# A graph, feed-forward and expert network in two layers: the order of steps of each engine set by a forward pass in the first layer too, and by four passes in the last stream

## The edit

The first layer's list is now given as `Work` items per engine (`first_work`: engine, duration, what it needs, lag of what it gives), and `looked_ahead` makes each engine's own order of it, from the next 14 steps of the three compute engines and 8 of SyncE. Steps that held two parts on one engine are cut in two (`gelu` and `ht_hi`, `added` and `rows_lo`, `update_a`, `update_b`, `update_c`). `looked_ahead` can now make several passes: after a pass it works out the latest start of each step, walking back from the end, and in the next pass VectorE and ScalarE take, of the steps that can begin equally early, the one with the earlier latest start. The pass whose modelled end is first is kept. The last stream makes four passes with 20 steps of TensorE and 40 of VectorE and ScalarE in view (12 each before), and takes the arrival of a window's data to lag 6.0 in place of 3.0. The arithmetic, the tiles, the buffers and GpSimd's own order are as before.

```diff
--- before.py
+++ after.py
@@ -666,7 +666,6 @@
 
     def graph():
         yield pieces
-        plan.append(("weights",))
         h = 0
         for g, tiles in enumerate(SGROUPS):
             a0, L = tiles[0], len(tiles)
@@ -699,7 +698,147 @@
     interleave(units() if fast else [], both_kinds(graph(), kinds), QB, QM)
     while picks:
         pick()
-    return plan if fast else [(step, n) for n in range(NPIECE) for step in SPLIT_STEPS.values()] + plan
+    if fast:
+        return looked_ahead(plan, first_work, FIRST_AHEAD)
+    return in_order([(step, n) for n in range(NPIECE) for step in SPLIT_STEPS.values()] + plan, first_work)
...
+def first_work(tok, _):
+
+    step, *x = tok
+    out = []
+
+    def add(engine, what, us, needs, gives=None, lag=0.0, **more):
+        out.append(Work(engine, what, us, lag, tuple(n for n in needs if n), what if gives is None else gives, **more))
+
+    if step == "edges":
+        u, = x
+        fetched = 2 * u < 10
+        for p in (2 * u, 2 * u + 1):
+            add("POOL", ("gather", p), 2.5, [p >= RU and ("edges", (p - RU) // 2)], lag=LANDING)
+        if fetched:
+            add("SP", tok, 0.9, [u and ("onehot", u + 1)], gives=("fetch", u), lag=3.0)
+        add("DVE", tok, 3.0 if fetched else 0.28, [fetched and ("fetch", u), u + 2 >= RH and ("edges", u + 2 - RH)],
+            gives=("onehot", u + 2))
+        add("PE", tok, 0.85, [("gather", 2 * u), ("gather", 2 * u + 1), u >= 2 and ("onehot", u),
...
+    elif step == "tile":
+        t, = x
+        add("PE", tok, 0.25 * len(TW[t]), [("shift", t), ("evac", TW[t][-1]), t and ("sums", t - 1)], lag=LATE)
+        add("ACT", ("sums", t), 0.55, [tok])
+    elif step == "inputs":
+        k, = x
+        add("DVE", tok, 1.95, [("sums", k), k >= 2 and ("turn_uv", k - 2)])
+    elif step == "turn_uv":
+        k, = x
+        add("PE", tok, 0.43, [("inputs", k)], lag=LATE, bank=2, frees=("uv_lo", k), known=(("product", k - 1),) if k else ())
+        add("ACT", ("uv_hi", k), 0.59, [tok, k and ("product", k - 1)])
...
+    elif step == "pick":
+        n, = x
+        if n:
+            needs = [("picked", n - 1)] + [("taken", half_of(GROUPS[g][-1])) for g in range(EARLY) if n == NPICK - 1]
+        else:
+            needs = [("edges", NJ - 1), ("evac", NW - 1), ("sums", NT - 1), ("wsum", NSUM - 1)]
+            needs += [("token", k) for h in range(NSUM, len(HALVES)) for k in HALVES[h]]
+        add("DVE", tok, 2.6, needs, gives=("part", n))
+        if n < NPICK - 1:
+            add("PE", tok, 0.1, [("part", n)], gives=("picked", n), lag=0.4)
...
-    for step, *x in plan:
+    for step, *x in plan["PE"]:
...
-        elif step == "weights":
-            on.wait_ge(S.w_lo, len(pieces))
...
         elif step == "product":
             k, = x
             bank = 4 + k % 2
+            on.wait_ge(S.w_lo, len(pieces))
             on.wait_ge(S.uv_lo, k + 1)
...
                 on.wait_ge(S.ht_lo, q - 1)
             a.activation(b.TF[:, q % 2, 0:n], PB[bank][:, 0:n], ACT.Gelu_apprx_tanh,
                          bias=b.fb1[:, m:m + 1]).then_inc(S.gelu, 1)
+        elif step == "ht_hi":
+            h, m = x
+            n, q = P * len(HALVES[h]), 8 * h + m
             on.wait_ge(S.gelu, q + 1)
             if q >= 3:
                 on.wait_ge(S.out_mm, q - 2)
...
-    return looked_ahead(plan) if fast else in_order(plan)
+    return looked_ahead(plan, work_of, AHEAD, 4) if fast else in_order(plan, work_of)
...
-AHEAD = {"PE": 12, "ACT": 12, "DVE": 12, "SP": 24, "POOL": 1}
+AHEAD = {"PE": 20, "ACT": 40, "DVE": 40, "SP": 24, "POOL": 1}
 HOP, DRAIN, SWAP, SPARE = 0.06, 0.15, 1.28, 0.1
-GATHER, LANDING = 5.08, 2.1
+GATHER, LANDING, LATE = 5.08, 2.1, 2.5
+FIRST_AHEAD = {"PE": 14, "ACT": 14, "DVE": 14, "SP": 8, "POOL": 1}
 
...
-        add("SP", tok, 2.6, [w >= RN and ("factors", last_unit(w - RN))], lag=3.0)
+        add("SP", tok, 2.6, [w >= RN and ("factors", last_unit(w - RN))], lag=6.0)
...
-def looked_ahead(plan):
+def looked_ahead(plan, work_of, ahead, passes=1):
 
     slot_of = {x[1]: x[3] for x in plan if x[0] == "weights"}
-    queue = {e: [] for e in AHEAD}
+    queue = {e: [] for e in ahead}
     for tok in plan:
         for work in work_of(tok, slot_of):
             queue[work.engine].append(work)
-    taken = {e: [] for e in AHEAD}
-    clock, at, freed = {e: 0.0 for e in AHEAD}, {}, {}
+    log = one_pass(queue, ahead, None)
+    for _ in range(passes - 1):
+        log = min(log, one_pass(queue, ahead, latest_starts(log)), key=last_end)
+    return {e: [work.step for t, work, needs in log if work.engine == e] for e in ahead}
+
+
+def last_end(log):
+    return max(t + work.us for t, work, needs in log)
+
+
+def latest_starts(log):
+
+    end, due, start, pe = last_end(log), {}, {}, None
+    for t, work, needs in reversed(log):
+        done = due.get(work.gives, end + work.lag) - work.lag
+        if work.engine == "PE":
+            done = done if pe is None else min(done, pe)
+            pe = done - work.us
+        start[work.engine, work.step] = done - work.us
+        for n in needs:
+            due[n] = min(due.get(n, end), done - work.us - HOP)
+    return start
+
+
+def one_pass(queue, ahead, latest):
+
+    queue = {e: list(works) for e, works in queue.items()}
+    clock, at, freed, log = {e: 0.0 for e in ahead}, {}, {}, []
     turn, table = 0, "gelu"
 
+    def all_needs(work):
+        bank = ROUND[turn % len(ROUND)] if work.bank == "turn" else work.bank
+        return work.needs + ((freed[bank],) if bank in freed else ())
+
     def begin(work):
-        bank = ROUND[turn % len(ROUND)] if work.bank == "turn" else work.bank
-        needs = work.needs + ((freed[bank],) if bank in freed else ())
+        needs = all_needs(work)
         if any(n not in at for n in needs + work.known):
             return None
         return max([clock[work.engine]] + [at[n] + HOP + SPARE for n in needs])
 
     while any(queue.values()):
         best = None
-        for e in AHEAD:
+        for e in ahead:
             kinds, first = set(), None
-            for n, work in enumerate(queue[e][:AHEAD[e]]):
+            for n, work in enumerate(queue[e][:ahead[e]]):
                 kind = kind_of(work.step)
                 if kind in kinds:
                     continue
                 kinds.add(kind)
                 t = begin(work)
-                if t is not None and (first is None or t < first[0]):
-                    first = (t, n)
+                if t is not None:
+                    key = (t, latest[e, work.step] if latest and e in ("DVE", "ACT") else 0.0, n)
+                    if first is None or key < first:
+                        first = key
             if first and (best is None or first[0] < best[0]):
-                best = (first[0], e, first[1])
+                best = (first[0], e, first[2])
         t, e, n = best
         work = queue[e].pop(n)
+        needs = all_needs(work)
         if work.bank is not None:
             bank = ROUND[turn % len(ROUND)] if work.bank == "turn" else work.bank
             turn += work.bank == "turn"
@@ -2106,11 +2306,11 @@
             t, table = t + SWAP, work.table
         clock[e] = t + work.us
         at[work.gives] = clock[e] + work.lag
-        taken[e].append(work.step)
-    return taken
-
-
-def in_order(plan):
+        log.append((t, work, needs))
+    return log
+
+
+def in_order(plan, work_of):
 
     taken = {e: [] for e in AHEAD}
     for tok in plan:
```

More of the change, by code:

```diff
@@ L701, in first_plan @@
         pick()
-    return plan if fast else [(step, n) for n in range(NPIECE) for step in SPLIT_STEPS.values()] + plan
+    if fast:
[16 more added lines that the diff above has]
+        add("PE", tok, 0.85, [("gather", 2 * u), ("gather", 2 * u + 1), u >= 2 and ("onehot", u),
+                              u % 3 == 0 and u >= 6 and ("evac", u // 3 - 2)], lag=LATE)
+    elif step == "evac":
+        w, = x
+        add("ACT", tok, 0.37, [("edges", last_unit(w)), w >= RW and ("tile", tiles_of(w - RW)[1])])
+    elif step == "shift":
+        t, = x
+        add("DVE", tok, 0.3 * len(TW[t]), [t and ("tile", t - 1), t and ("shift_out", t - 1)])
+        add("SP", ("shift_out", t), 0.45, [tok], lag=2.5)
+    elif step == "tile":
+        t, = x
+        add("PE", tok, 0.25 * len(TW[t]), [("shift", t), ("evac", TW[t][-1]), t and ("sums", t - 1)], lag=LATE)
[7 more added lines that the diff above has]
+        add("ACT", ("uv_hi", k), 0.59, [tok, k and ("product", k - 1)])
+    elif step == "uv_lo":
+        k, = x
+        add("DVE", tok, 0.69, [("uv_hi", k), k and ("product", k - 1)])
+    elif step == "product":
+        k, = x
+        add("PE", tok, 1.4, [("uv_lo", k), k == 0 and ("onehot", 6)], lag=LATE, bank=4 + k % 2, frees=("embed", k))
+    elif step == "embed":
+        k, = x
+        add("DVE", tok, 1.0, [("product", k)])
+        add("ACT", ("ssq", k), 0.6, [tok])
+    elif step == "length":
+        g, = x
```

(128 more changed lines are left out.)

## The program it belongs to

```python
# first layer, graph part
t1 = feat @ W1
msg = (t1[src] + feat[src] * feat[dst] @ W2) / sqrt(out_deg[src] * out_deg[dst])
embed = leaky_relu(where(in_cnt > 0, t1 + segment_sum(msg, dst), 0) + b)
x = x + embed / max(norm(embed), 1e-12)
# first layer, routed feed-forward part: sel is the 3124 rows of largest weight
weights = layernorm(x) @ wr + br
y = (gelu(sel @ w1 + b1) @ w2 + b2) * w_sel      # sel: the selected rows of layernorm(x)
x = x + layernorm(x) + scatter(y)
# second layer, graph attention with 8 heads and a residual, feed-forward, layer norms
ee = exp(leaky_relu(a_src[src] + a_dst[dst]) - emax[dst])
out = layernorm(segment_sum(h[src] * ee / denom[dst], dst) + xn @ W_res + bias)
x = x + out + gelu(out @ ffn_w1 + ffn_b1) @ ffn_w2 + ffn_b2
# second layer, 8 experts of three products each, mixed by a softmax
h = relu(bn(x @ W1[e] + b1[e])); h = relu(bn(h @ W2[e] + b2[e]))
x = x + layernorm(x) + sum_e softmax(mean(x) @ Wr + br)[e] * (h @ Wo[e] + bo[e])
```

## The kernel as it stood

| | |
|---|---|
| time before, median of 3 | 2962.41 us (2953.72 to 2963.69) |
| profiled execution | 2962.49 us |
| its span | 2960.6 us |
| TensorE matmul busy | 2331.5 us, 79% |
| VectorE busy | 1908.2 us, 64% |
| ScalarE busy | 1310.0 us, 44% |
| GpSimd busy | 1763.1 us, 60% |
| mean granted TensorE clock | 0.91 |

### Its profile

One profiled execution on the slowest core, in us unless ns is written; L12 is line 12 of the kernel. 1 busy time (PEld: TensorE's weight loads), 2 busy tenths in 40 slices (PEclk: granted clock), 3 DMA queues, 4 the chain that ended last, 5 costly groups with the idle time before them and its releaser, 6 DMA issues.

```text
span 2960.6 us, 49620 instructions
## 1 busy us (share of the span) xinstructions
PE 2331.5 (79%) x17049; PEld 1902.6 (64%) x17049; DVE 1908.2 (64%) x5104; ACT 1310.0 (44%) x2730; POOL 1763.1 (60%) x1695
## 2 busy tenths in 40 slices
PE   8337577566667756575369999999999999999998
PEld 7215455355555545474147878878778788788887
DVE  9614445344344445664577788787887887977754
ACT  6103233233333323243135565655555655556665
POOL 0377777777777772464777776665675655754000
PEclk9999788799898887787579999999999999999999
DMA  3544444444544441057668886776776777766434
GB/s 110 160 140 135 142 145 137 141 139 144 148 140 139 141 137 49 22 179 208 191 174 267 249 257 216 227 236 205 230 239 200 228 225 216 245 204 207 145 127 137
DMA packets 287449, 516.67 MB, mean 175 GB/s; under 512 B 85454, under 2 KB 180817, under 8 KB 287189
## 3 DMA queue, kind: packets, MB, share of 16 engines
q1 hardware_dynamic: 208613, 297.79, 31.2%
q0 software_dynamic: 75264, 212.04, 25.7%
q10 hardware_dynamic: 3312, 3.55, 0.4%
HBM read 451.42 MB, written 61.78 MB: 173 GB/s over the span
## 4 chain that ended last, share of the span: by engine, by line
PE 39%; POOL 6%; DVE 5%; issue 3%; DMA 1%; ACT 0%; SPq 0%; POOLq 0%; DVEq 0%; ACTq 0%
PE PB L117 33%; POOL G L2355 6%; PE PB L2384 3%; DVE G L2696 1%; DMA G<-tab,SRCL 1%; DVE XR L2882 1%; PE PB L2409 1%; PE PB L2410 1%; DVE AR L2740 0%; PE PB L2397 0%; DMA RI<-resd 0%; DVE AR L2738 0%; PE PB L2451 0%; PE PB L2465 0%; PE PB L2420 0%
## 5 line engine op out<-in xcount | busy, mean ns | idle before, releaser
L2355 POOL DMA_INDIRECT G<-tab,SRCL x784 | 894.4, 1141 | 472.3 <-PE PB L2384 241.2
L906 POOL DMA_INDIRECT G<-tab,SRCL x784 | 768.1, 980 | 261.2 <-issue 245.9
L2612 ACT ACTIVATE TFm<-PB,BIA,SCL 128x512 f32<-128x512 f32 (+2 forms) x416 | 313.0, 753 | 389.8 <-PE PB L117 371.9
L944 PE MATMUL PB<-G,OR 128*32 128x257 f32 x1568 | 148.8, 457 | 265.6 <-issue 238.0
L117 PE MATMUL PB<-MW,H2h 128*128 128x256 f32 x1568 | 291.7, 285 | 3.3 <-DVE H2l L2870 3.3
L117 PE MATMUL PB<-YTMh,MW 128*128 128x512 f32 (+2 forms) x832 | 294.3, 403 | 0.0
L117 PE MATMUL PB<-H1h,MW 128*128 128x512 f32 (+2 forms) x832 | 284.7, 393 | 3.0 <-DVE H1l L2870 2.3
L117 PEld LDWEIGHTS PB<-MW,H2h 128*128 128x128 f32 x1568 | 243.6, 190 | 12.2 <-issue 6.8
L944 PEld LDWEIGHTS PB<-G,OR 128*32 128x32 f32 x1568 | 37.2, 117 | 324.2 <-issue 312.0
L1189 DVE TENSOR_TENSOR HTl<-TF,HTh 128x256 fp32r<-128x256 f32 (+1 forms) x200 | 83.4, 421 | 249.1 <-ACT HTh L1263 246.7
L2696 DVE TENSOR_TENSOR G<-G 128x1024 f32<-128x1024 f32 x196 | 238.4, 1216 | 1.0
(11 more groups left out here) (343 smaller groups left out, 6502.0 us busy)
## 6 DMA issues: line engine op xcount, KB each, us to landing
MW<-msplit SPq DMA_DIRECT2D x312, 512.0 KB, 4.1
G<-tab,SRCL POOLq DMA_INDIRECT x1568
ROW<-relrow SPq DMA_DIRECT2D x196, 96.0 KB
msplit<-FWs SPq DMA_DIRECT2D x68, 256.0 KB
tab<-ACC SPq DMA_DIRECT2D x7, 896.0 KB, 7.4
resd<-RSG SPq DMA_DIRECT2D x49, 128.0 KB, 2.5
AR<-tab SPq DMA_DIRECT2D x49, 128.0 KB, 4.5
RI<-resd SPq DMA_DIRECT2D x49, 128.0 KB
```

Of the source, the lines that this page charges most:

```text
L906: po.indirect_dma_start(b.G[:, s % RU, q, 0:256], None, c.tab0, bass.IndirectOffsetOnAxis(ap=c.SRCL[:, 2 * s + q:2 * s + q + 1].bitcast(U3 ...
L944: ins = pe.matmul(PB[w % 2][Q * q:Q * q + Q, 0:257], b.OR[:, u % RH, q, :], b.G[:, (2 * u + q // 2) % RU, q % 2, :], start=first, stop=last)
L2355: po.indirect_dma_start(b.G[:, j % RP, u, :], None, c.tab1, bass.IndirectOffsetOnAxis(ap=c.SRCL[:, 4 * j + u:4 * j + u + 1].bitcast(U32), ...
L2612: a.activation(b.TM[:, m, 0:n], PB[of][:, 0:n], ACT.Relu, bias=b.BIA[:, l, q:q + 1], scale=b.SCL[:, l, q:q + 1]).then_inc(S.h2_relu if l e ...
```

## Measured

The edit saved 1.6% of the run time.

The changed kernel takes 2915.53 us (median of 8 runs, 2913.43 to 2916.19), the one before in the same runs 2963.88 us (8 runs). The ratio is 0.9835, 95% interval 0.9821 to 0.9849: 48 us less. The profiled execution of the changed kernel has a span of 2918.2 us and took 2920.25 us, about 5 us more than its median, so stretches of this one trace are good to a few microseconds.

The account below looks back on a forecast made before the run. The change removes no work, only gaps: GpSimd's gathers bound the first layer, a nearly full TensorE the last stream. 15 + 12 - 4 + 2 = 25 us, so 2962 - 25 = 2937 us; 2908 to 2961 us 8 times in 10.

Parts of the forecast that it names:

- The gathers of the first layer would end where they did: First layer, up to 1132 us: GpSimd's gathers set the pace, its 261.2 us idle can't shrink, so the last gather stays.
- 15 us from the tail behind the last gather: 110 us behind the first layer's last gather: 10 us from the first 40, 2 from the selection, 3 from the rest.
- 12 us of TensorE's 25.4 us wait for VectorE's split of the window, less 4 us of new waits: Last stream: order by due time puts the split first and wins half the wait; new orders cost 4 us back.
- 2 us in the first 150 us of the last stream: The 150 us before TensorE's full stretch, with TensorE busy 71.9 us, are led by gathers: only 2 us gained there.
- The rival, TensorE standing for late data by 30 us more: Last stream: VectorE and ScalarE stand at late-data steps, TensorE waits 30 us more; ends at 2982 us; chance of slower 0.11.

## Looking back

### Why the prediction came out as it did

The main cause of the measured 48 us (2963.88 to 2915.53) is two orders of steps, one in the last stream, worth 25 to 31 us, and one in the first layer, worth some 20 us. In the last stream VectorE no longer leaves the low part of a finished window of edge sums lying while TensorE needs its PSUM bank for the next one: that wait was 25.4 us and is 2.1 us. With the new order of the last stream alone the kernel was 30.5 us faster. In the first layer each engine now fills its gaps behind the last gather with work that it has ready: when the selection of rows ended, 158 matmuls (23.1 us) were still to do before and 56 (10.3 us) after. With own orders in the first layer alone the kernel was 21.7 us faster, and with them only from edge unit 184 of 196 on 14.5 us.

I forecast 2937 us from 2962, a gain of 25 us. The direction was right, and so were the two places that carry most of the gain; the measured time is inside the range I gave, but the gain was nearly twice the forecast. Point by point:

- **The gathers of the first layer would end where they did.** This step failed. I read GpSimd's idle time (261.2 us, nearly all its own issue), which indeed stayed (261.3), and took the gathers' own duration to be fixed. It fell from 980 to 970 ns on average (7.4 us over 784 gathers), and the last gather came 7.7 us sooner. The three traces with an in-order walk up to there had it at 1131.3, 1134.5 and 1133.9 us, the five with own orders at 1121.9 to 1123.9. In time it is worth 2 us (own orders up to edge unit 184 alone, at the edge of what can be told) to 7 us.
- **15 us from the tail behind the last gather.** Right in the sum: 14.5 us with the own orders in the tail alone. Its parts were off and made up for each other: I gave 10 up to the selection, 2 in it and 3 behind it; the traces of the kernels before and after show 7.0, 0.9 and 8.5. I had taken GpSimd's 21.7 us of updates to hold the last part at 33 us. They didn't hold it: that part had stood 11 us above them, and it shrank to 25 us with updates of 20.3 us, which ended at 1213.8 us, ahead of the last feed-forward step at 1217.6. What is left there is a wait of TensorE, 12.4 us long, for a split that comes behind VectorE's own updates.
- **12 us of TensorE's 25.4 us wait for VectorE's split of the window, less 4 us of new waits.** Right mechanism, both sizes too small. The wait went from 25.4 to 2.1 us, not by half. With a single pass of the planner, and so without the order by due time (the latest start of each step), it was back at 24.7 us and the kernel 20.2 us slower than with the full change. With one pass and a rule that this split goes first at a tie, 15.7 of the 20.2 us were won again. New waits did come, and more than 4 us of them: TensorE's idle time in the middle of the last stream fell from 37.1 to 28.2 us in the full change's trace, 8.9 us and not the 25 us that the wait lost there (25.4 to 0.2), so some 16 us of other idle time came. The net of 8 us that I had forecast is near these 8.9 only because the two errors made up for each other. That stretch is 24 us shorter all the same: TensorE's busy time in it also fell by 15 us, of which 8 had moved ahead. The other 7 us stay open; over the whole last stream the same 10,390 matmuls show 1433.4 us of busy time before and 1427.5 after.
- **2 us in the first 150 us of the last stream.** Too small. TensorE does 83.10 us of work in the first 170 us and not 74.88, so 8.2 us moved from the full stretch into one led by gathers. The kernel with own orders in the first layer alone, and so an earlier start of the last stream, has 74.6 us of work there. A kernel with the wider views, the later arrival of a window's data and a single pass has the 8 us, and is about 5 us faster than that one. No run tells the views from the arrival. I had read "led by gathers" as "nothing to win", though a TensorE busy for less than half of such a stretch can take over work from a later one where it is full.
- **The rival, TensorE standing for late data by 30 us more.** It didn't come. The largest wait of TensorE after the first 170 us of the last stream is 9.3 us in total.

So the term that was mis-sized most is the last stream: 10 us forecast, 25 to 31 measured with the parts of the change alone or left out, and 21.5 in the two traces.

### What to carry to other kernels

Where one engine is full, look for the wait that recurs once per group and name the small step of a less busy engine behind it; one rule that puts this step first at ties gave 15.7 us here, and four passes of a planner 20.2. How late the small step comes on average matters less than where: its delays still sum to 104.6 us (111.5 before), but TensorE no longer waits for them. Where a stage is led by something that can't be hurried, ask whether the full engine of the next stage can do part of its work there. When engines walk one list in the same order, the cost shows at the ends of stages, where there is no other work to fill the gaps: 14.5 us here from the last 6% of the edge units on.

### What the runs showed of the hardware

Between 300 and 1100 us a gather on GpSimd took 942 to 955 ns with no VectorE instruction beside it, and some took over 1.05 us. Counted over the first layer's 784 gathers, with the sum of what those over 1.05 us took above 0.95 us:

| | gathers over 1.05 us | what these took above 0.95 us, sum | last gather starts |
|---|---|---|---|
| before | 98 | 22.6 us | 1131.3 |
| last stream's order alone | 93 | 26.0 us | 1134.5 |
| own orders in the tail alone | 102 | 24.5 us | 1133.9 |
| own orders in the head alone | 73 | 14.5 us | 1122.8 |
| first layer's orders alone | 75 | 16.2 us | 1123.9 |
| one pass in the last stream | 67 | 13.8 us | 1121.9 |
| the full change | 65 | 13.5 us | 1123.6 |

Between 300 and 1100 us none of the 222 gathers (before) and none of the 128 (after) that had no VectorE instruction beside them was among the long ones. Beside the split that reads two tiles from SBUF (HTl from TF and HTh) 47 of 149 were long before and 17 of 146 after; beside the split that reads one of its inputs from PSUM (YTl) 0 of 24 and 2 of 25. (These counts take every gather that the split touches, whatever else lies beside it.) The number of gathers that met the HTl split hardly changed, only how many of them were long, and gathers with any VectorE instruction beside them grew from 400 of 622 to 499 of 627.

What tells the long ones apart is which of the two began first. In the eight traces, between 300 and 1100 us, 474 gathers had one HTl split and no other VectorE instruction beside them. In 61 of them the split had begun at least 0.045 us before the gather and ran on for more than 0.15 us: each of these gathers was lengthened (0.970 to 1.205 us) and ended 0.81 to 0.84 us behind the split's end. Of the other 413 none took over 0.966 us. Beside one split that reads an input from PSUM (YTl or UVl) none of 157 gathers took over 0.962 us, though 38 of them met the same timing.

The Trainium skill (SBUF — State Buffer, Who interferes with whom) says that a VectorE instruction with two inputs in SBUF contends with a GpSimd instruction that reads SBUF, and that one with at most one such input, outside the 2-port modes, doesn't. The traces agree: a gather reads its row numbers (SRCL) from SBUF. That the own orders won their 7.4 us of gather time by moving VectorE's work to another phase of the gathers is argued from these counts; no run changed the phase alone.
